# Last stage of a gated two-layer block: written out in a skewed order over seven sequences, with host-side weight layouts and part of gamma and beta on GpSimd

## The chip, the cores and the metric

One core of a Trainium2 chip runs the whole program. The metric is the device time of one execution in microseconds (us); several executions are given by their median. The engines are TensorE (PE, whose weight loads are PEld), VectorE (DVE), ScalarE (ACT), GpSimd (POOL) and SyncE (SP, which only issues DMAs here). They run independently and hand work over by semaphores; each goes through its own instructions strictly in order.

## What is computed

Eight sequences of 256 tokens with 256 channels go through two layers, each an attention over a context and a feed-forward part, all added to a residual stream. Cut to what matters:

```python
x = x + tanh(g_xattn[0]) * L0_xattn(layernorm(x), ctx, mask, ...)   # softmax attention
x = x + tanh(g_ffn[0])   * L0_ffn(layernorm(x), ...)                # top-8 of 32 experts
x = x + tanh(g_xattn[1]) * L1_xattn(layernorm(x), ctx, ...)         # linear attention
x = x + tanh(g_ffn[1])   * L1_ffn(layernorm(x), ...)                # ternary weights

# L1_xattn: q = x@Wq.T; gate = sigmoid(x@Wg.T+bg); phi(t) = where(t>0, t+1, exp(t))
#   attn = phi(q) @ kv_summary / (phi(q).k_sum + eps);  out = (attn*gate) @ Wo.T
# L1_ffn: bitlinear(layernorm(gelu(bitlinear(x, w1, b1)), gamma, beta), w2, b2)
#   bitlinear rounds each token to 255 levels of its largest absolute value and
#   each weight to -1, 0 or 1 times the mean absolute weight
```

The last two lines of the sum are the stage that the change rewrites. Its hidden width is 1024.

## The kernel before, in words

`program` runs four parts one after the other: `setup`, `attention` (first attention), `experts` (first feed-forward) and `tail` (the whole second layer). Between parts all engines meet at a barrier. The residual stream of all eight sequences lies in SBUF as `x_all` from `experts` on; the summaries of the second attention (`kv_all`, `ksum_all`) were made in `attention`.

`tail` takes one sequence b at a time, as two tiles of 128 tokens (n = 0, 1, the halves). Helpers, each run by one engine:

- Linear attention. DVE `norm_stats` and POOL `norm_scale` make mean and 1/sqrt(variance), DVE `normalise` makes xn; PE `turn_x` transposes, ACT `copy_x` moves it to SBUF; PE `project` makes queries and gates; ACT `exps` makes exp, relu and tanh; DVE `feature_map` combines exp and relu into phi (line 1618). POOL `sequence_summary` puts the sequence's summary into `kvd`; PE `attend`; DVE `divide`; PE `turn_attended`; DVE `gate` (1640); PE `project_out`; DVE `add_linear` (1644) adds to the stream.
- Feed-forward. DVE `feed_stats` and POOL `feed_scale`; DVE `scale_y` (1660 to 1674) normalises and scales by 127 over the largest value; ACT `round_y`, PE `turn_y`, ACT `copy_y`; PE `widen` multiplies by w1 into four PSUM banks; DVE `bias` (1679) scales and adds b1, one instruction of 1024 columns per half; ACT `gelu` with the row sum; DVE `centre` (1685, 1687) subtracts the mean and multiplies by gamma; ACT `square` sums squares; POOL `hidden_scale` makes 1/sqrt; DVE `scale_h` (1696 to 1705) multiplies by it, adds beta, and finds the largest value and its reciprocal; ACT `round_h` (1567, 1569), PE `turn_h` (1482), ACT `copy_h` (1573), PE `narrow` (1488); DVE `add_feed` (1709, 1712) adds w2's result and b2 to the stream. SP sends the sequence out.

The order is a software pipeline: `pipeline` runs two or three partial steps, then a hardware loop over the sequences, then partial steps. In one pass i of the loop an engine does the front of sequence i, the attention's back half of i-1 and the feed-forward of i-2; on DVE the last additions are those of i-3. So the feed-forward of one sequence, from statistics to rounding, stands within a single pass of each engine.

```python
if feed:
    bias(i - 2, 1)
    centre(i - 2, 0)
    centre(i - 2, 1)
    scale_h(i - 2, 0)
    scale_h(i - 2, 1)
```

Ahead of it `tail` transposes the weights: PE turns Wq, Wg, Wo (1398) and the two quantised feed-forward matrices (1406, 1411), ACT copies them out (1520 to 1530), and POOL issues five DMAs for the biases, gamma and beta (1756, 1758) before its first `norm_scale`. `experts` loads these weights, quantises them on DVE (1163 to 1167) between its own work, and transposes the router weights on PE (955).

Of the kernel before, what the change touches and what calls it, by code (L numbers as in the profile page):

```python
# [25 lines left out]
F32 = mybir.dt.float32  # L26
# [38 lines left out]
GH = 4  # L65
# [54 lines left out]
def setup(nc, a, w, ps):  # L120

    with ExitStack() as stack:
# [11 lines left out]
        rows_in = m.sem("rows_in")  # L134
# [81 lines left out]
def attention(nc, a, w, ps, kparts_dram, qparts_dram, x1_dram):  # L216
# [20 lines left out]
    with ExitStack() as stack:  # L237
# [37 lines left out]
        x1_out = m.sem("x1_out")  # L275
# [540 lines left out]
def experts(nc, a, w, ps, x1_dram, wT_dram):  # L816
# [9 lines left out]
    with ExitStack() as stack:  # L826
# [6 lines left out]
        rw_nat = m.sb("rw_nat", [E, D], F32)  # L833
# [22 lines left out]
        wmean = m.sb("wmean", [P, 2], F32)  # L856
        winv = m.sb("winv", [P, 2], F32)
# [8 lines left out]
        FEED = ((flat(w["f1_nat"]), flat(w["f1_q"])), (flat(w["f2_nat"]), flat(w["f2_q"])))  # L866
# [10 lines left out]
        rwT_ready = m.sem("rwT_ready")  # L877
        rwT_copied = m.sem("rwT_copied")
# [44 lines left out]
        with nc.Block() as block:  # L923
            @block.sync
            def _(sp):
# [26 lines left out]
            def _(pe):  # L952
                pe.wait_ge(rw_in, 16)
                for kt in range(KT):
                    mm = pe.transpose(bank(2)[:, kt * E:(kt + 1) * E], rw_nat[:, kt * P:(kt + 1) * P], eye[0:E, 0:E])
                mm.then_inc(rwT_ready, 1)

# [19 lines left out]
                pe.wait_ge(rwT_copied, 1)  # L977
# [106 lines left out]
            def _(dve):  # L1084
# [163 lines left out]
def tail(nc, a, w, ps, out):  # L1248

    x_all, eye, passed = w["x_all"], w["eye"], w["passed"]  # L1250
    nat, mats_in = w["t_nat"], w["mats_in"]
    f1_q, f2_q, wmean_127 = w["f1_q"], w["f2_q"], w["wmean_127"]
# [4 lines left out]
    def bank_b(i):  # L1257
        return bank(i).bitcast(BF16)

    def flat(t):  # L1260
        return t[:, :, :].rearrange("p a b -> p (a b)")

    with ExitStack() as stack:
        m = Pool(nc, stack)
        wq = m.sb("wq1", [P, KT, D], F32)
        wg = m.sb("wg1", [P, KT, D], F32)
        wo = m.sb("wo1", [P, KT, D], F32)
        f1 = m.sb("f1", [P, KT, F], BF16)
# [6 lines left out]
        b2_bc = m.sb("b2_bc", [P, D], F32)  # L1275
        half_pow = m.sb("t_half_pow", [P, ST], F32)


# [10 lines left out]
        mv = m.sb("t_mv", [P, ST, 2], F32)  # L1289
        rstd = m.sb("t_rstd", [P, ST], F32)  # L1290

# [8 lines left out]
        dq = m.sb("dq", [P, ST], F32)  # L1300
        hf = [m.sb(f"hf{n}", [P, F], F32) for n in range(ST)]
        hq = [m.sb(f"hq{n}", [P, F], BF16) for n in range(ST)]
        hqT = [m.sb(f"hqT{n}", [P, F], BF16) for n in range(ST)]
        hg = [m.sb(f"hg{n}", [P, F], F32) for n in range(ST)]
        hsq = m.sb("hsq", [P, F], F32)
# [7 lines left out]
        y = [m.sb(f"y{n}", [P, D], F32) for n in range(ST)]  # L1313

        rows_in = m.sem("t_rows_in")
        bg_in = m.sem("bg_in")
        half_set = m.sem("t_half_set")
        half_bg_done = m.sem("half_bg_done")
        eye_b_done = m.sem("eye_b_done")
        turned = m.sem("t_turned")  # L1320
        mats_done = m.sem("t_mats_done")
        fT_ready = m.sem("fT_ready")

# [18 lines left out]

# [3 lines left out]
        scaled = m.sem("scaled")  # L1346
        yq_done = m.sem("yq_done")
# [4 lines left out]
        gelu_done = m.sem("gelu_done")  # L1352
        h_mean = m.sem("h_mean")
        squared = m.sem("squared")
        h_rstd = m.sem("h_rstd")
        h_step = m.sem("h_step")
        hq_done = m.sem("hq_done")
        hqT_ready = m.sem("hqT_ready")
        hqT_copied = m.sem("hqT_copied")
        y_ready = m.sem("y_ready")  # L1360
        y_step = m.sem("y_step")
        x4_done = m.sem("x4_done")
        sent = m.sem("sent")

        def x_tile(b, n):
            return x_all[:, bass.ds(b * ST + n, 1), :].rearrange("p a d -> p (a d)")

        def x_tiles(b):
            return x_all[:, bass.ds(b * ST, ST), :].rearrange("p n d -> p (n d)")

        def pipeline(e, step, stages):
            for i in range(stages - 1):
                step(i, 0, i + 1)
            with e.Fori(stages - 1, B) as i:
                step(i, 0, stages)
            for n in range(1, stages):
                step(B + n - 1, n, stages)  # L1380

        with nc.Block() as block:
            @block.sync
            def _(sp):
                with sp.Fori(0, B) as b:
                    sp.wait_ge(x4_done, ST * (b + 1))
                    sp.dma_start(out[bass.ds(b, 1)].rearrange("b (n p) d -> p (b n) d", p=P),
                                 x_all[:, bass.ds(b * ST, ST), :]).then_inc(sent, 16)
                sp.wait_ge(sent, 16 * B)

            @block.tensor
            def _(pe):
                pe.wait_ge(mats_in, 16 * 3)
                for i in range(3):
                    for kt in range(KT):
                        for n in range(KT):
                            c = kt * D + n * P
                            mm = pe.transpose(bank(i)[:, c:c + P], nat[:, i, n, kt * P:(kt + 1) * P], eye[:, :])
                    mm.then_inc(turned, 1)
                pe.wait_ge(mats_done, 3)  # L1400

                def turn_feed_weights():
                    pe.wait_ge(eye_b_done, 1)
                    for kt in range(KT):
                        for r in range(W1):
                            mm = pe.transpose(bank_b(4 + kt)[:, r * P:(r + 1) * P], f1_q[:, r, kt * P:(kt + 1) * P], eye_b[:, :])
                        mm.then_inc(fT_ready, 1)
                    for r in range(W1):
                        for n in range(KT):
                            c = (r % 4) * D + n * P  # L1410
# [498 lines left out]
```

## Time and profile before

| | us |
|---|---|
| median of 3 runs | 1580.35 (1578.31 to 1583.19) |
| the profiled execution: its time | 1576.73 |
| the profiled execution: its span | 1574.8 |
| `tail`, from the barrier to the end of the span | 1330.8 to 1574.8 |

| engine | busy us | share of the span |
|---|---|---|
| PE | 1378.5 | 88% |
| DVE | 1014.8 | 64% |
| ACT | 842.9 | 54% |
| POOL | 439.0 | 28% |

The shares are averages over parts with different limits, so they say little about `tail`: there the mean clock that TensorE was granted lies at 0.62 to 0.9 of full speed, and no engine is near 100%. A change in that stage has to be read from its own rows. In the rows below a time in brackets is how long the engine sat idle before the instruction, with what ended the wait.

### The profile page before, as it was taken

The page shows a single profiled execution, that of the slowest core. Times are in us where ns is not written, and L with a number is a line of the kernel's source. Part 1 is how long each engine was busy: PE and PEld are TensorE (multiplying, and loading weights), DVE is VectorE, ACT ScalarE, POOL GpSimd, SP SyncE. Part 2 cuts the span into 40 slices and gives each one's busy share as a digit, 9 for nine tenths or more (in the row PEclk, how much of TensorE's full clock was granted, in tenths as well). Part 3 has the DMA queues.
Part 4 walks back from the last instruction along what each step waited for, and adds up shares of the span by engine and source line. Part 5 has one row for each costly group of instructions (what it writes and reads, how often), then busy time and mean ns, then how long its engine had stood idle before and what let it go on. Part 6 is the DMA issues. An engine that isn't in the chain of part 4 may idle for free. (4 is left out here: it accounts for less than half of the span.)

```text
span 1574.8 us, 26191 instructions
## 1 busy us (share of the span) xinstructions
PE 1378.5 (88%) x9888; PEld 983.8 (62%) x9896; DVE 1014.8 (64%) x1810; ACT 842.9 (54%) x1176; POOL 439.0 (28%) x443
## 2 busy tenths in 40 slices
PE   3999999999999999999993699999799997666553
PEld 3747557476584764846642588888688886444432
DVE  4586695876958768587685444434545454587875
ACT  3493773947839468395591243433233333556664
POOL 1032121311213112221102154545345454111210
PEclk9999999999999999999996599999999999867775
DMA  7836819459095490863804364453252532000000
GB/s 209 285 143 195 298 43 290 161 170 322 16 297 181 136 336 22 275 218 95 307 2 141 91 150 113 96 129 81 71 140 70 140 71 82 2 13 7 7 14 14
DMA packets 112845, 213.80 MB, mean 136 GB/s; under 512 B 43368, under 2 KB 82192, under 8 KB 110704
## 3 DMA queue, kind: packets, MB, share of 16 engines
q1 hardware_dynamic: 111312, 208.21, 43.2%
q0 software_dynamic: 1440, 4.33, 0.9%
q8 instruction: 61, 1.00, 0.3%
q14 instruction: 32, 0.26, 0.0%
HBM read 147.20 MB, written 65.31 MB: 135 GB/s over the span
## 5 line engine op out<-in xcount | busy, mean ns | idle before, releaser
L572 ACT ACTIVATE probs<-ps 128x1024 f32<-128x1024 f32 (+1 forms) x416 | 413.9, 1027 | 33.1 <-PE ps L464 33.1
L719 DVE TENSOR_SCALAR probs<-probs,prob_max 128x1024 f32<-128x1024 f32 (+1 forms) x416 | 335.8, 821 | 70.0 <-ACT probs L572 64.5
L479 PE MATMUL ps<-probs,vaug 128*32 128x256 f32 (+1 forms) x3328 | 264.2, 391 | 8.9 <-DVE probs L719 8.6
L1197 DVE TENSOR_TENSOR hu<-sg,wb 128x512 f32<-128x512 f32 x96 | 99.4, 1035 | 203.8 <-ACT sg L1075 195.0
L464 PEld LDWEIGHTS ps<-qstk,kstk 64*128 64x128 f32 (+1 forms) x1664 | 120.1, 180 | 165.1 <-ACT probs L572 116.1
L464 PE MATMUL ps<-qstk,kstk 64*128 64x256 f32 (+1 forms) x1664 | 205.4, 327 | 2.5 <-ACT probs L572 2.5
L1242 POOL TENSOR_TENSOR h_lo<-hw,h_hi 128x512 fp32r<-128x512 f32 x96 | 125.4, 1307 | 223.8 <-ACT h_hi L1077 223.8
L1077 ACT CAST h_hi<-hw 128x512 fp32r<-128x512 f32 x96 | 59.6, 621 | 200.1 <-DVE hw L1201 200.1
L540 ACT ACTIVATE ek<-ps 128x256 f32<-128x256 f32 (+1 forms) x104 | 39.8, 383 | 162.2 <-PE ps L384 162.2
L992 PE MATMUL ps<-whi_d,h_hi 128*128 128x256 f32 x392 | 111.9, 285 | 6.2 <-POOL h_lo L1242 6.2
L479 PEld LDWEIGHTS ps<-probs,vaug 128*32 128x32 f32 (+1 forms) x3328 | 66.3, 108 | 72.1 <-DVE probs L719 21.9
L992 PE MATMUL ps<-whi_d,h_lo 128*128 128x256 f32 x392 | 110.8, 283 | 0.0
L992 PE MATMUL ps<-wlo_d,h_hi 128*128 128x256 f32 x392 | 110.8, 283 | 0.0
L424 PE MATMUL ps<-ctx,phi 128*128 128x257 f32 (+1 forms) x416 | 108.8, 384 | 0.0
L663 DVE TENSOR_TENSOR vaug<-ps,bv_bc 128x256 f32<-128x256 f32 (+1 forms) x104 | 42.6, 410 | 94.1 <-ACT rk L541 93.2
L1075 ACT ACTIVATE sg<-ps 128x512 f32<-128x512 f32 x96 | 57.3, 597 | 76.9 <-PE ps L992 76.8
L795 POOL CAST ctxT_hi<-ctxT_raw 128x400 fp32r<-128x400 f32 (+1 forms) x56 | 30.4, 547 | 235.4 <-DMA ctxT_raw<-ctxT 169.7
L384 PE MATMUL ps<-wvk_hi,ctxT_hi 128*128 128x512 f32 (+1 forms) x208 | 91.4, 440 | 0.0
L424 PEld LDWEIGHTS ps<-ctx,phi 128*128 128x128 f32 (+1 forms) x416 | 77.4, 189 | 15.7
L992 PE MATMUL ps<-e_xnT_hi,whi_g 128*128 128x512 f32 x192 | 77.5, 403 | 9.4 <-DVE ps L1186 9.4
L992 PEld LDWEIGHTS ps<-whi_d,h_hi 128*128 128x128 f32 x392 | 74.9, 191 | 15.4 <-POOL h_lo L1242 10.8
L801 POOL TENSOR_TENSOR ctxT_lo<-ctxT_raw,ctxT_hi 128x400 fp32r<-128x400 f32 (+1 forms) x56 | 64.5, 1152 | 64.1 <-DVE probs L719 64.1
(246 smaller groups left out, 2777.6 us busy)
## 6 DMA issues: line engine op xcount, KB each, us to landing
kstk<-kparts SPq DMA_DIRECT2D x16, 3202.0 KB, 11.9
kparts<-kpart SPq DMA_DIRECT2D x64, 400.5 KB, 5.4
kparts<-kpart SPq DMA_DIRECT2D x64, 400.0 KB, 5.9
wb<-wT_rows SPq DMA_DIRECT2D x34, 384.0 KB, 5.4
ctxT_raw<-ctxT SPq DMA_DIRECT2D x16, 800.5 KB, 8.3
ctx<-ctx SPq DMA_DIRECT2D x8, 1536.0 KB
wb<-wT_rows SPq DMA_DIRECT2D x34, 256.0 KB, 4.8
qstk<-qparts SPq DMA_DIRECT2D x16, 512.0 KB, 4.9
```

The lines of the kernel that those rows point to most:

```text
L384: mm = pe.matmul(out, lhs(x, kt), rhs(y, kt), start=(n == 0), stop=(n == 3 * KT - 1))
L424: mm = pe.matmul(bank(6 + i, D + 1), phi[0:n, t % 3, i * P:(i + 1) * P], ctx[0:n, t, :], start=(t == 0), stop=(t == NT - 1))
L464: mm = pe.matmul(ps[0:n, c:c + S], kstk[rows, h // 2, t * P:t * P + n], qstk[rows, h // 2, :], start=True, stop=True)
L479: mm = pe.matmul(ps[32 * j:32 * j + 32, c:c + S], vaug[0:n, t, h * VW:h * VW + 32], probs[0:n, u % PROBS, COL[j]:COL[j] + S], start=(t == ...
L572: act.activation(probs[0:n, u % PROBS, :], ps[0:n, c:c + 2 * BANK], ACT.Exp).then_inc(exp_done, 1)
L719: dve.tensor_scalar(probs[0:n, u % PROBS, :], probs[0:n, u % PROBS, :], PROB_MIN, w["prob_max"][0:n, c:c + 1], ALU.max, ALU.min).then_inc( ...
L801: pool.tensor_tensor(lo_t[:, kt, c:c + n], raw_t[:, kt, c:c + n], hi_t[:, kt, c:c + n].bitcast(F32), ALU.subtract).then_inc(next_lo, 1)
L992: mm = pe.matmul(out, x, y, start=start and n == 0, stop=(n == len(pairs) - 1), skip_group_check=not start)
L1075: act.activation(sg[:, s % 2, :], bank(s % 2), ACT.Silu).then_inc(silu_done, 1)
L1077: act.copy(h_hi[s % 2][:, :], hw[:, s % 2, :]).then_inc(hhi_done, 1)
L1197: dve.tensor_tensor(hu[:, :], sg[:, s % 2, :], wb[p][:, s // 2, (s % 2) * BLK:(s % 2 + 1) * BLK], ALU.mult).then_inc(weighted, 1)
L1242: pool.tensor_tensor(h_lo[s % 2][:, :], hw[:, s % 2, :], h_hi[s % 2][:, :].bitcast(F32), ALU.subtract).then_inc(h_ready, 1)
```

## The change

`experts` and `tail` are changed; `setup` and `attention` only hand two semaphores on. The weights come from the host already transposed (`layouts`), into the tiles where they are used; the router's too. Two small bias loads and the scaling of `half_bg` and `b2_bc` move into `experts`; b1, gamma and beta are loaded by SP at the start of `tail`. In `tail` the loop is gone: every engine's instructions for 14 steps are written out, with a fixed order in each step, and a sequence passes through seven steps (i to i-6). The hidden layer's work is divided anew: DVE `normalise_h` subtracts the mean and multiplies by 1/sqrt in one instruction of one tensor and two scalars; POOL `gamma_h` multiplies by gamma, for both halves; beta is added by POOL (`beta_h`) for half 0 and by DVE (`shift_h`) for half 1; `limit_h` finds the largest value. `widen` works in pieces of 512 columns over a ring of three PSUM banks, and `bias` too, four per sequence. b2, times the tanh gate, is added to the stream by POOL (`add_bias`), so `add_feed` is one instruction per half; the factors 127, tanh and 1/2 are folded into other constants. Queries and gates, the transposed x and y, and the two halves' last product now share banks, with the waits that this needs.

```diff
--- before.py
+++ after.py
-                sp.dma_start(rw_nat[:, :], a["L0_ffn_router_w"]).then_inc(rw_in, 16)
+                sp.dma_start(rw[:, :, :], a["rwT"].rearrange("(k p) e -> p k e", p=P)).then_inc(rw_in, 16)
...
+                sp.dma_start(w["half_bg"][:, :], a["bg1"]).then_inc(w["t_bias_in"], 16)
+                sp.dma_start(w["b2_bc"][:, :], rows_of(a["L1_ffn_b2"])).then_inc(w["t_bias_in"], 16)
...
                 dve.memset(ones[:, :], 1.0)
+                dve.memset(gains[:, 0:1], 1.0)
+                dve.tensor_copy(gains[:, 1:2], w["tanh_g"][:, 3:4])
+                dve.wait_ge(w["t_bias_in"], 16 * 2)
+                dve.tensor_scalar(w["half_bg"][:, :], w["half_bg"][:, :], 0.5, None, ALU.mult)
+                dve.tensor_scalar(w["b2_bc"][:, :], w["b2_bc"][:, :], w["tanh_g"][:, 3:4], None, ALU.mult)
...
-            pe.wait_ge(mats_in, 16 * 3)
-            for i in range(3):
...
-                    mm.then_inc(turned, 1)
...
+                def widen(b, c):
+                    n, g = c // HCH, CH * b + c
...
+                    if g >= RING:
+                        pe.wait_ge(biased, g - RING + 1)
+                    for kt in range(KT):
+                        mm = pe.matmul(bank(4 + g % RING), yqT[:, kt * S + n * P:kt * S + (n + 1) * P],
+                                       f1[:, kt, (c % HCH) * BANK:(c % HCH + 1) * BANK], start=(kt == 0), stop=(kt == KT - 1))
+                    mm.then_inc(h_ready, 1)
...
+                    dve.scalar_tensor_tensor(hf[n][:, r], bank(4 + g % RING), dq[b % 2][:, n:n + 1], b1_bc[:, r], ALU.mult, ALU.add
...
-                    dve.scalar_tensor_tensor(hg[n][:, :], hf[n][:, :], neg_mean[n][:, 0:1], gam_bc[:, :], ALU.add, ALU.mult
...
-                    dve.scalar_tensor_tensor(h, h, hrstd[n][:, 0:1], bet_bc[:, :], ALU.mult, ALU.add).then_inc(h_step, 1)
...
+                def normalise_h(b, n):
+                    dve.wait_ge(h_rstd[n], 2 * b + 2)
+                    if b > 0:
+                        dve.wait_ge(hq_done[n], 2 * b)
+                    dve.tensor_scalar(hz[n][:, :], hf[n][:, :], neg_mean[n][:, 0:1], hrstd[n][:, 0:1], ALU.add, ALU.mult
+                                      ).then_inc(z_done[n], 1)
+
+                def shift_h(b, n):
+                    dve.wait_ge(gam_done[n], b + 1)
...
+                    dve.tensor_tensor(hz[n][:, :], hz[n][:, :], bet_bc[:, :], ALU.add).then_inc(bet_done[n], 1)
...
-                    dve.scalar_tensor_tensor(y[n][:, :], bank(5 + 2 * n, D), hdq[n][:, 0:1], b2_bc[:, :], ALU.mult, ALU.add
...
+                    dve.scalar_tensor_tensor(x_tile(b, n), y_bank, hdq[n][:, 0:1], x_tile(b, n), ALU.mult, ALU.add
...
+                for i in range(STEPS):
+                    if live(i - 6):
+                        limit_h(i - 6, 1)
+                    if live(i):
+                        norm_stats(i)
...
-                for dst, src in ((b1_bc, "L1_ffn_b1"), (gam_bc, "L1_ffn_gamma"), (bet_bc, "L1_ffn_beta"), (b2_bc, "L1_ffn_b2")):
-                    pool.dma_start(dst[:, :], rows_of(a[src])).then_inc(rows_in, 16)
...
+                def gamma_h(b, n):
+                    pool.wait_ge(z_done[n], b + 1)
...
+                    pool.tensor_tensor(hz[n][:, :], hz[n][:, :], gam_bc[:, :], ALU.mult).then_inc(gam_done[n], 1)
...
+                def add_bias(b):
+                    pool.wait_ge(f_step, 6 * b + 2)
+                    pool.tensor_tensor(x_all[:, b * ST:(b + 1) * ST, :], x_all[:, b * ST:(b + 1) * ST, :],
...
+            "rwT": v["L0_ffn_router_w"].T, "wq1T": v["L1_xattn_Wq"].T, "wg1T": v["L1_xattn_Wg"].T, "wo1T": v["L1_xattn_Wo"].T,
+            "bg1": v["L1_xattn_bg"].reshape(KT, P).T, "f1T": v["L1_ffn_w1"].T, "f2T": v["L1_ffn_w2"].T}
```

How the orders stand. VectorE, the hidden layer of one sequence before (hf, hg: the halves' hidden values; hmax their largest; line numbers are those of the kernel before):

```order
L1679 SCALAR_TENSOR_TENSOR hf0<-ps,dq,b1_bc 128x1024
L1640 SCALAR_TENSOR_TENSOR at<-eg,ps 128x512
L1679 SCALAR_TENSOR_TENSOR hf1<-ps,dq,b1_bc 128x1024
L1685 TENSOR_SCALAR neg_mean0<-hsum0 128x1
L1687 SCALAR_TENSOR_TENSOR hg0<-hf0,neg_mean0,t_gam 128x1024
L1685 TENSOR_SCALAR neg_mean1<-hsum1 128x1
L1687 SCALAR_TENSOR_TENSOR hg1<-hf1,neg_mean1,t_gam 128x1024
L1696 SCALAR_TENSOR_TENSOR hg0<-hg0,hrstd0,t_bet 128x1024
L1698 TENSOR_REDUCE hmax0<-hg0 128x1
```

VectorE in the changed kernel, the middle of a full step (its own line numbers; hz: normalised hidden values, yn: the normalised input of the feed-forward):

```order
L1656 BN_AGGR mv3<-st3 128x2 x2
L1697 TENSOR_SCALAR hz1<-hf1,neg_mean1,hrstd1 128x1024
L1691 TENSOR_SCALAR neg_mean0<-hsum0 128x1
L1686 SCALAR_TENSOR_TENSOR hf1<-ps,dq1,b1_bc 128x512
L1663 TENSOR_SCALAR yn<-x_all,mv3,rstd3 128x256 x2
```

The end of the same step and the start of the next:

```order
L1675 TENSOR_SCALAR yn<-yn,qs 128x256 x2
L1704 TENSOR_TENSOR hz1<-hz1,t_bet 128x1024
L1612 TENSOR_SCALAR t_xn<-x_all,t_mv0,t_rstd0 128x256 x2
L1697 TENSOR_SCALAR hz0<-hf0,neg_mean0,hrstd0 128x1024
L1686 SCALAR_TENSOR_TENSOR hf1<-ps,dq1,b1_bc 128x512
L1618 SCALAR_TENSOR_TENSOR t_phi<-eq,t_phi 128x512
L1709 TENSOR_REDUCE hmax1<-hz1 128x1
```

So bias, mean, normalisation and limit of one half no longer follow each other: attention work of later sequences stands between them, and the two gamma instructions are gone from VectorE.

GpSimd before, in the steps after its loop:

```order
L1781 TENSOR_SCALAR mv3<-mv3 128x2
L1783 TENSOR_TENSOR rstd3<-mv3,t_half_pow 128x2
L1788 TENSOR_SCALAR hvar0<-hvar0 128x1
L1790 TENSOR_TENSOR hrstd0<-hvar0,t_half_pow 128x1
L1788 TENSOR_SCALAR hvar1<-hvar1 128x1
L1790 TENSOR_TENSOR hrstd1<-hvar1,t_half_pow 128x1
```

and in the changed kernel, from one multiplication by gamma to the next of the other half:

```order
L1811 TENSOR_TENSOR hz0<-hz0,t_gam 128x1024
L1781 COPY t_kvd<-kv_all 128x2x128
L1782 TENSOR_TENSOR t_kvd<-heads_eye,ksum_all 128x2x8
L1817 TENSOR_TENSOR hz0<-hz0,t_bet 128x1024
L1803 TENSOR_SCALAR hvar1<-hvar1 128x1
L1805 TENSOR_TENSOR hrstd1<-hvar1,t_half_pow 128x1
L1797 TENSOR_TENSOR x_all<-x_all,b2_bc 128x512
L1773 TENSOR_SCALAR t_mv1<-t_mv1 128x2
L1775 TENSOR_TENSOR t_rstd1<-t_mv1,t_half_pow 128x2
L1791 TENSOR_SCALAR mv3<-mv3 128x2
L1793 TENSOR_TENSOR rstd3<-mv3,t_half_pow 128x2
L1811 TENSOR_TENSOR hz1<-hz1,t_gam 128x1024
```

Four wide instructions per sequence are new on GpSimd, in one queue with the small ones; the copy of the summary (1781) waits for PE's `attend` of the sequence before, and `beta_h` (1817) stands behind it.

## Rows read from the trace of the kernel before

**Rows 1.** Windows: stretches of the stage; us long, then each engine's busy us (instructions).

```profile
core 0: us, PE busy (x) PEld busy (x) DVE busy (x) ACT busy (x) POOL busy (x), PEclk, DMA share, GB/s
1325.00:1355.80 30.80, 19.86 (x116) 16.52 (x116) 10.08 (x27) 11.14 (x18) 7.09 (x15) 0.89 0.16 55
1516.80:1574.80 58.00, 26.45 (x130) 16.38 (x132) 37.84 (x82) 28.91 (x37) 6.71 (x12) 0.62 0.04 14
```

**Rows 2.** Windows: five loop passes, 1382.5 to 1516.8 us, their sums and means.

```profile
sum 134.30, PE 84.29 PEld 59.99 DVE 105.72 ACT 84.12 POOL 24.59; mean PE 16.86 PEld 12.00 DVE 21.14 ACT 16.82 POOL 4.92
```

**Rows 3.** Waits, 1355 to 1575 us: who waited for whom; us in all, times, longest.

```profile
DVE hf L1679 <- PE ps L1475: 18.1, 9, 3.9
...
DVE hg L1696 <- POOL hrstd L1790: 6.3, 8, 0.8
```

**Rows 4.** Timeline of the stage's start: start us, us, engine, instruction, idle before.

```profile
1330.78 0.75 DVE L1604 BATCH_NORM_STATS2 t_st<-x_all 128x6 f32<-128x256 f32 x2 [0.55 <-PEq L923]
...
1333.65 0.54 POOL L1758 DMA_DIRECT2D b_bc<-L_ffn_b  x1
...
1335.30 0.80 DVE L1613 TENSOR_SCALAR t_xn<-x_all,t_mv,t_rstd 128x256 f32<-128x256 f32 x2 [3.37 <-POOL t_rstd L1766]
...
1337.55 3.48 PE L1429 MATMUL ps<-t_xnT,wq 128*128 128x256 f32 x8 [0.68 <-ACT t_xnT L1534]
...
1343.53 0.69 DVE L1618 SCALAR_TENSOR_TENSOR t_phi<-eq,t_phi 128x512 f32<-128x512 f32 x1 [7.35 <-ACT t_phi L1540]
...
1355.17 0.69 DVE L1618 SCALAR_TENSOR_TENSOR t_phi<-eq,t_phi 128x512 f32<-128x512 f32 x1 [2.07 <-ACT t_phi L1540]
```

**Rows 5.** Groups by shape, 1330 to 1575 us, VectorE: busy us, mean ns.

```profile
L1696 DVE SCALAR_TENSOR_TENSOR hg<-hg,hrstd,t_bet 128x1024 f32<-128x1024 f32 x16 | 20.5, 1284 | 6.4 <-POOL hrstd L1790 6.3
L1687 DVE SCALAR_TENSOR_TENSOR hg<-hf,neg_mean,t_gam 128x1024 f32<-128x1024 f32 x16 | 20.5, 1284 | 0.6
...
L1709 DVE SCALAR_TENSOR_TENSOR y<-ps,hdq,b_bc 128x256 f32<-128x256 f32 x16 | 7.7, 481 | 10.8 <-PE ps L1488 10.8
...
L1705 DVE TENSOR_SCALAR hqs<-hqs 128x1 f32<-128x1 f32 x16 | 2.5, 154 | 0.0
```

**Rows 6.** Single lines, whole span: ns min/median/max.

```profile
L719 DVE TENSOR_SCALAR probs<-probs,prob_max x416: 646/753/1482, 67.3 to 823.5; 128x1024 f32<-128x1024 f32 x128, 65x1024 f32<-65x1024 f32 x11
...
L776 POOL TENSOR_TENSOR dl<-dl,gam x8: 1261/1290/1292, 151.4 to 840.9; 128x512 f32<-128x512 f32 x8
...
L1230 POOL TENSOR_TENSOR wlo_g<-raw_g,whi_g x17: 1808/1849/1852, 876.1 to 1308.2; 128x768 fp32r<-128x768 f32 x17
L1230 POOL TENSOR_TENSOR wlo_u<-raw_u,whi_u x17: 1802/2332/2337, 877.9 to 1313.3; 128x768 fp32r<-128x768 f32 x17
...
L1201 DVE TENSOR_TENSOR hw<-hu,ps x96: 686/687/690, 904.4 to 1323.3; 128x512 f32<-128x512 f32 x96
```

**Rows 7.** Timeline of the experts, 1287 to 1292 us, GpSimd, then VectorE.

```profile
1287.28 2.33 POOL L1230 TENSOR_TENSOR wlo_u<-raw_u,whi_u 128x768 fp32r<-128x768 f32 x1
1289.56 1.48 POOL L1242 TENSOR_TENSOR h_lo<-hw,h_hi 128x512 fp32r<-128x512 f32 x1
...
1288.59 1.30 DVE L1163 TENSOR_SCALAR f_nat<-f_nat,winv  x1
1289.92 1.40 DVE L1165 TENSOR_SCALAR f_nat<-f_nat  x1
```

**Rows 8.** Timeline of the end: last half's chain from rounding to the last addition.

```profile
1564.70 1.15 ACT L1567 ACTIVATE hg<-hg,hqs 128x1024 f32<-128x1024 f32 x1
...
1571.06 0.48 DVE L1709 SCALAR_TENSOR_TENSOR y<-ps,hdq,b_bc 128x256 f32<-128x256 f32 x1 [3.27 <-PE ps L1488]
1571.58 0.49 DVE L1712 SCALAR_TENSOR_TENSOR x_all<-y,tanh_g,x_all 128x256 f32<-128x256 f32 x1
```

**Rows 9.** Timeline of the experts' start: PE's second transposition, VectorE's wait for the transposed choice.

```profile
860.59 1.94 PE L964 MATMUL ps<-eye,e_xn 128*128 128x128 f32 x8 [0.78 <-DVE e_xn L1107]
...
893.06 1.76 DVE L1186 MEMSET ps<- 128x2048 f32 x1 [4.62 <-ACT wT L1067]
```

More of the change, by code:

```diff
@@ L1565, in round_h, with scale_h @@
+                    act.activation(hsq[n][:, :], hf[n][:, :], ACT.Square, bias=neg_mean[n][:, 0:1], accum_out=hvar[n][:, :]
+                                   ).then_inc(squared[n], 1)
+                def scale_h(b, n):
+                    act.wait_ge(h_step[n], 4 * b + 4)
+                    act.activation(hz[n][:, :], hz[n][:, :], ACT.Copy, scale=hqs[n][:, 0:1], bias=ROUND).then_inc(hq_done[n], 1)
                 def round_h(b, n):
-                    act.wait_ge(h_step, 6 * (ST * b + n + 1))
@@ L1594, in _ @@
-                pipeline(act, step, 3)
+                    act.wait_ge(hqT_ready[n], b + 1)
+                    if b > 0:
+                        act.wait_ge(y_ready[n], b)
+                    act.copy(hqT[n][:, :], hT_bank).then_inc(hqT_copied[n], 1)
+                for i in range(STEPS):
+                    if live(i - 6):
+                        copy_h(i - 6, 0)
+                    if live(i - 4):
+                        copy_y(i - 4)
+                    if live(i - 5):
+                        gelu(i - 5, 1)
+                    if live(i - 6):
+                        scale_h(i - 6, 1)
+                    if live(i - 5):
+                        square(i - 5, 1)
+                    if live(i - 6):
+                        round_h(i - 6, 1)
+                    if live(i - 4):
+                        gelu(i - 4, 0)
+                    if live(i - 5):
+                        scale_h(i - 5, 0)
+                    if live(i - 2):
+                        copy_x(i - 2)
+                    if live(i - 6):
+                        copy_h(i - 6, 1)
+                    if live(i - 4):
+                        square(i - 4, 0)
+                    if live(i - 5):
+                        round_h(i - 5, 0)
+                    if live(i - 2):
+                        exps(i - 2)
+                    if live(i - 3):
+                        round_y(i - 3)
+                    if live(i - 2):
+                        tanh(i - 2)
@@ new lines, in beta_h @@
+                def beta_h(b, n):
+                    pool.wait_ge(gam_done[n], b + 1)
+                    if b == 0:
+                        pool.wait_ge(rows_in[2], 16)
+                    pool.tensor_tensor(hz[n][:, :], hz[n][:, :], bet_bc[:, :], ALU.add).then_inc(bet_done[n], 1)
+                for i in range(STEPS):
+                    if live(i - 2):
+                        norm_scale(i - 2)
+                    if live(i - 4):
+                        feed_scale(i - 4)
+                    if live(i - 6):
+                        gamma_h(i - 6, 1)
+                    if live(i - 5):
+                        hidden_scale(i - 5, 0)
+                        gamma_h(i - 5, 0)
+                    if live(i - 2):
+                        sequence_summary(i - 2)
+                    if live(i - 5):
+                        beta_h(i - 5, 0)
+                        hidden_scale(i - 5, 1)
+                        add_bias(i - 5)
```

544 lines of the change are left out of this document (252 added, 292 removed).

## The prediction

> **What bounds the kernel now.** The windows come first. The last stage runs from 1330.8 us to the span's end at 1574.8, 244.0 us: some 25 us of opening, six passes of the loop, and a closing of 58.0 us. In neither end is an engine near its limit: the opening's window has PE busy for 19.86 of 30.80 us, the closing's VectorE for 37.84 of 58.00 [rows 1]. Five passes take 134.30 us, 26.86 each, in which VectorE is busy 21.14, PE 16.86, ACT 16.82, GpSimd 4.92 [rows 2]. So VectorE sets the period together with 5.7 us in which it waits, and the waits view says for what: the product by w1 before `bias`, and the root before `scale_h` [rows 3]. It waits because the whole hidden layer of one sequence stands in one pass, each step behind the one just made. The opening then shows what the first sequence waits for: 3.37 us for GpSimd, which issues five DMAs ahead of its first root, and a first feature map that ends at 1344.2 [rows 4].
>
> **The hidden layer on VectorE.** A full step of the changed kernel has the same work as a pass, less the following. Two gamma instructions at 1284 ns [rows 5] give way to two of one tensor and two scalars; the nearest row of that kind and size took 646 ns at its fastest [rows 6], so 2 x 0.64 = 1.28 us less. Two beta instructions at 1284 ns become one of 1024 columns: 1.28 less. The four last additions, 481 ns each [rows 5], become two: 0.96 less. `bias` in four pieces of 512 columns out of PSUM, 687 ns each as the nearest row has it [rows 6], is 2.75 in place of two of 1024 columns at 1.28 like the others: 0.18 more. Three one-column multiplications by 127 at 154 ns [rows 5] go: 0.46 less. That leaves 21.14 - 1.28 - 1.28 - 0.96 + 0.18 - 0.46 = 17.3 us. Bounds of the new instruction are 646 and 1482 ns, the least and the most of that row; I take the least, as the large values there stand beside other engines' work, and cost that apart below.
>
> **What stays of the waits.** Bias, mean, normalisation and limit of one half now stand a good part of a step apart, with attention work of later sequences between. So the waits for PE and GpSimd shown above should go, but for about 0.6 us for PE (three banks for four pieces: the fourth `widen` needs the first `bias` done) and 0.6 for VectorE's own results in the short chains. Both are estimates; their bounds are 0 and the 5.7 of now.
>
> **GpSimd's new work and its price to VectorE.** A multiplication of two tensors took 1.29 us at 512 columns and 1.85 at 768; one line through them gives 2.41 at 1024. The other 768-column row has a median of 2.33, which by the same line gives 3.4 [rows 6]. I take 2.41, since it agrees with two rows that hardly vary. Per sequence GpSimd gets 3 x 2.41 for gamma twice and beta once, and 1.26 for b2: 8.5 us more, 13.4 with its 4.92. Within 22 us this is no bound of its own.
>
> But it can hold VectorE. In the experts two of VectorE's one-source instructions end 0.28 us after the GpSimd instruction that ran beside them, 1.30 and 1.40 us long [rows 7], while instructions with an operand in PSUM stayed at 686 to 690 ns, all 96 of them [rows 6]. I read that as: an instruction of VectorE whose operands all lie in SBUF waits for GpSimd's wide one to end. Where that happens is set by the order. `gamma_h` of half 1 starts when `feed_scale` ends, which also releases `scale_y` on VectorE: its first instruction waits the whole 2.4. `gamma_h` of half 0 starts when `normalise_h` of half 0 ends; behind that stand an addition and a `bias`, both with a PSUM operand, and then the feature map with two SBUF sources, which waits some 1.4. `beta_h` and `add_bias` fall beside PSUM work for most of their length, 0.1 more. Together 3.9. The page "Advanced Engine Details and Errata" of the Trainium skill, on VectorE performance modes, says that the second SBUF port of VectorE is shared with GpSimd, so that two-port instructions and GpSimd's block each other. Rows 7 agree for one-source instructions; by that rule alone the feature map, with two sources, would not wait, which would make the result 8 us lower than the sum here.
>
> **The period** is thus 17.3 + 0.6 + 0.6 + 3.9 = 22.4 us, between 21 and 24 by the bounds of waits and blocking. PE at 16.9 and ACT at 16.8 stay below.
>
> **Opening.** Of the weights' transposition PE and ACT are relieved, but the first sequence waited for GpSimd instead; the three long loads of SP replace GpSimd's five issues and are needed some 27 us later. Of the 3.37 us of wait [rows 4] 2.1 go: the first feature map ends 11.2 us after the start, at 1342.0. From there to the end of step 3 I put 13.4 us; the chain from one feature map to the next took 11.6 before [rows 4], and statistics and `scale_y` come on top. Step 4 (first `widen`, four biases, mean, normalisation) has 11.7 us of VectorE work, 4.8 of waits, since nothing lies between the steps of sequence 0 yet, and ends at 1371.9.
>
> **Steps 5 to 10** are 6 x 22.4 = 134.4, less what is not there: in step 5 the limit and additions (2.6), from step 8 on the statistics (0.9), from 9 the normalisation (1.6), in 10 the feature map and its wait (2.0), and what these remove in the later steps, 9.0 in all: 125.5, to 1497.4. **Steps 11 and 12** have no attention left and GpSimd paces them: 3 x 2.41 + 1.26 + 2 x 0.9 = 10.3 each, plus 3.4 in which it waits for VectorE: 24.0, to 1521.4. **Step 13**: the last limit 1.7, then rounding, transposition, product and addition as at the end of the kernel before, 1564.70 to 1571.06, 6.4 us, and one addition of 0.5 [rows 8]: 8.6. The sending out takes the 2.7 between the last addition and the span's end. The new end is 1532.7, against 1574.8: 42.1 us less. Its profiled execution took 1576.73, so 1534.6; that execution lies 3.6 below the median of the runs, 1580.35, so **1538 us**. Its own range is 1526 to 1552: the period's bounds are 9 us over six steps, opening and closing 5.
>
> **Costed at nothing.** In the experts the router's load by SP is longer, but PE's turn of a sequence waits 0.78 us for `e_xn`, not for the weights [rows 9]; without that cover it costs up to 3 us. The two bias loads and four short VectorE instructions lie in front of a wait of 4.62 us [rows 9]. PE's and ACT's transpositions at the stage's start were beside the wait for GpSimd.
>
> **Rivals.** *Everything is blocked* (0.20): no wide GpSimd instruction runs beside SBUF work of VectorE. For it: both instructions in rows 7 were held. Against: much of VectorE's step reads PSUM. The period becomes 17.3 + 8.5 + 1.2 = 27.0, which is 4.6 more in six steps: 1566. That the skew opens no overlap and the period stays near 26.9 gives the same time and is counted here. *Nothing is blocked* (0.11): the stretched rows have another cause, as other transfers run in the experts. Then 3.9 go from six steps, and 1.4 in step 4: 1513. *Slower* (0.07): GpSimd and VectorE hold each other, so that besides everything being blocked the multiplication takes the 3.4 us of the stretched 768-column row. In six steps it stands three times on the path, and three times in each of the two closing ones: 24 x 1.0 on top of 1566 gives 1590. It decides from 3.0 us on, where 24 x 0.6 uses up the last 14 us of gain. For it speaks `wlo_u`, against it `wlo_g` beside it, with 1849 ns as median [rows 6]. In between, a multiplication of about 3.0 with all blocked gives no change (0.04).
>
> **How the numbers follow.** 0.3%, under 5 us, is about what a measurement of this kernel can tell from no change. My sum has 0.58. Faster by more: 0.58 + 0.20 + 0.11 = 0.89; within it 0.04; slower 0.07. The range reaches down to 1516, which takes in most of what lies between the unblocked case and the forecast, and up to 1566, where everything is blocked; left out are the slower case, no change, and the lower part of the unblocked one, under 0.2.
>
> **What would show it.** Right: feature maps some 22.4 us apart in the middle steps; `normalise_h` near 0.65 us and GpSimd's gamma near 2.4; the first instruction of `scale_y` stretched to over 2 us and the feature map to about 2, with few waits for PE or roots; the first feature map about 11 us after the stage's start; the two steps after the last attention paced by GpSimd; the experts as long as before. Wrong: a period near 27 with GpSimd busy beside a held VectorE; gamma at 3 us or more; VectorE waiting for `widen`, whose three banks would then be too few; or a later start of the stage.

## The result, and the profile after

| | before | changed |
|---|---|---|
| median of 4 runs, us | 1580.53 (1578.31 to 1583.19) | 1537.28 (1536.87 to 1539.37) |
| the profiled execution: its time / its span, us | 1576.73 / 1574.8 | 1537.55 / 1535.6 |
| VectorE busy per pass or full step of the last stage, us | 21.14 of 26.86 | 21.00 of 22.05 |

The ratio is 0.9728, with a 95% interval from 0.9711 to 0.9746. The forecast was 1538 us, and 1534.6 for the profiled execution.

The windows of the changed kernel: first the two steps in which nothing is absent, then the two steps that have no attention left, then pieces of the stage's opening.

```profile
core 0: us, PE busy (x) PEld busy (x) DVE busy (x) ACT busy (x) POOL busy (x), PEclk, DMA share, GB/s
1394.03:1416.33 22.30, 15.61 (x84) 11.52 (x84) 21.06 (x47) 16.77 (x23) 12.55 (x14) 0.81 0.04 13
1416.25:1438.05 21.80, 14.71 (x84) 10.97 (x84) 20.93 (x46) 16.77 (x23) 12.56 (x14) 0.81 0.04 12
1500.62:1524.45 23.83, 13.46 (x71) 7.67 (x69) 16.69 (x33) 18.10 (x24) 18.95 (x14) 0.57 0.07 23
1330.00:1334.00 4.00, 1.28 (x5) 0.91 (x6) 3.32 (x12) 0.81 (x2) 2.59 (x6) 0.50 1.00 341
1334.00:1338.00 4.00, 4.00 (x10) 3.15 (x11) 0.00 (x0) 1.43 (x2) 0.00 (x0) 0.50 0.08 34
1346.00:1350.00 4.00, 3.00 (x10) 1.77 (x8) 1.50 (x3) 0.03 (x1) 0.00 (x0) 0.65 0.00 0
```

VectorE sat idle for 5.7 us of a pass [rows 2]; now it is idle for 1.05 of 22.05 us, the mean of the first two lines. But what fills the rest is not all work. The timeline of VectorE in one step, and behind the last line of dots GpSimd's in the same stretch:

```profile
1406.18 2.77 DVE L1663 TENSOR_SCALAR yn<-x_all,mv,rstd 128x256 f32<-128x256 f32 x2
1408.99 0.69 DVE L1667 TENSOR_REDUCE amax<-yn 128x2 f32<-128x512 f32 x1
...
1412.55 0.81 DVE L1697 TENSOR_SCALAR hz<-hf,neg_mean,hrstd 128x1024 f32<-128x1024 f32 x1
1413.28 0.48 DVE L1719 SCALAR_TENSOR_TENSOR x_all<-ps,hdq,x_all 128x256 f32<-128x256 f32 x1
1413.67 0.74 DVE L1686 SCALAR_TENSOR_TENSOR hf<-ps,dq,b_bc 128x512 f32<-128x512 f32 x1
1414.33 2.00 DVE L1618 SCALAR_TENSOR_TENSOR t_phi<-eq,t_phi 128x512 f32<-128x512 f32 x1
...
1406.12 2.36 POOL L1811 TENSOR_TENSOR hz<-hz,t_gam 128x1024 f32<-128x1024 f32 x1
...
1413.44 2.34 POOL L1811 TENSOR_TENSOR hz<-hz,t_gam 128x1024 f32<-128x1024 f32 x1 [4.05 <-DVE hz L1697]
```

The two instructions of `scale_y` took 2.77 us where GpSimd's gamma of half 1 ran from 1406.12 to 1408.48; undisturbed, as at 1351.60 in the same trace, they take 0.74. The feature map began 0.9 us after gamma of half 0, took 2.00 instead of 0.69 [rows 4], and ended 0.55 us behind it. The two instructions between them, with an operand in PSUM, took their usual 0.48 and 0.74. So VectorE is held 2.03 + 1.31 = 3.3 us per step, and its own work is 21.00 - 3.3 = 17.7.

Terms of the sum, in the profiled executions:

| | forecast, us | measured, us |
|---|---|---|
| stage's start | at 1330.8 | at 1328.7 |
| to the end of the first feature map | 11.2 | 10.7 |
| to the end of step 3 | 13.4 | 16.0 |
| step 4 | 16.5 | 16.6 |
| steps 5 to 10 | 125.5 | 128.6 |
| steps 11 and 12 | 24.0 | 23.8 |
| step 13, and the sending | 8.6 + 2.7 | 8.6 + 2.6 |
| the stage | 201.9 | 206.9 |

Of the 2.1 us by which the stage starts earlier, 1.6 are there at 837 us already, in the first attention, whose work is the same in both kernels: they belong to the executions, not to the change. (The same instruction of that part starts between 834.5 and 838.5 us in the profiles of the ten experiments.) The stage itself became 37.1 us shorter, where 42.1 had been forecast.

### The profile page after: what moved, and what is told of

Same layout as the page of the kernel before. It is cut to its first block and busy times, and to the rows that moved or that the text cites. A ratio compares the mean times of both kernels' runs of the same rounds, so it can differ in the third digit from the quotient of the medians.

```text
span 1535.6 us, 25815 instructions
## 1 busy us (share of the span) xinstructions
PE 1365.9 (89%) x9850; PEld 974.2 (63%) x9850; DVE 1010.7 (66%) x1781; ACT 835.1 (54%) x1168; POOL 498.0 (32%) x470
## 3 DMA queue, kind: packets, MB, share of 16 engines
q8 instruction: 64, 1.05, 0.3%
## 5 line engine op out<-in xcount | busy, mean ns | idle before, releaser
L572 ACT ACTIVATE probs<-ps 128x1024 f32<-128x1024 f32 (+1 forms) x416 | 413.9, 1027 | 33.1 <-PE ps L464 33.1
```

Of the source, the lines that this page charges most:

```text
L572: act.activation(probs[0:n, u % PROBS, :], ps[0:n, c:c + 2 * BANK], ACT.Exp).then_inc(exp_done, 1)
```

## The experiments

Two theories. A: the skewed order brings the gain, by ending VectorE's waits, and the new division between VectorE and GpSimd gives back in held instructions what it takes off. B: the gain is the work taken off VectorE. The first two runs change one of the two each. The diffs are cut: waits, semaphores and slices over all columns are mostly left out.

**Order alone (e1).** In the changed kernel `gamma_h`, `beta_h` and `shift_h` go, and `normalise_h` becomes:

```diff
-dve.tensor_scalar(hz[n], hf[n], neg_mean[n], hrstd[n], ALU.add, ALU.mult)
+dve.scalar_tensor_tensor(hz[n], hf[n], neg_mean[n], gam_bc, ALU.add, ALU.mult)
+dve.scalar_tensor_tensor(hz[n], hz[n], hrstd[n], bet_bc, ALU.mult, ALU.add)
```

> The changed kernel's order, with gamma and beta back on VectorE in the two fused instructions of the kernel before (GpSimd keeps the roots, the summary and b2). Theory A, the order brings the gain and the division between engines gives back in held instructions what it takes off VectorE: a step of 22.3 us loses 2.8 (two of one tensor and two scalars, and the addition of beta) and the 3.4 by which scale_y's first instruction and the feature map are held, and gets four instructions of 1.28, so 21.2 us; six steps and two closing ones that GpSimd no longer paces give about 1527 us. Theory B, the gain is the work taken off VectorE, and the holding is not caused by gamma: 22.3 - 2.8 + 5.1 = 24.6 us a step, about 1551 us.

Measured: 1530.29 us, ratio 0.9669 (0.9652 to 0.9685). VectorE's timeline, two feature maps and the limits of half 1 with which the steps 11 and 13 begin:

```profile
1391.53 0.68 DVE L1618 SCALAR_TENSOR_TENSOR t_phi<-eq,t_phi 128x512 f32<-128x512 f32 x1
...
1412.03 0.68 DVE L1618 SCALAR_TENSOR_TENSOR t_phi<-eq,t_phi 128x512 f32<-128x512 f32 x1
...
1492.99 1.21 DVE L1715 TENSOR_REDUCE hmax<-hz 128x1 f32<-128x1024 f32 x1
...
1517.13 1.21 DVE L1715 TENSOR_REDUCE hmax<-hz 128x1 f32<-128x1024 f32 x1
```

A full step is 20.5 us, with 2.1 us more of VectorE's own work than the changed kernel (19.76 against 17.7) and nothing held: theory A, and faster than the change itself. Of the 6.4 us by which it is shorter than a pass of before, 1.4 are work taken off VectorE (21.14 to 19.76) and 5.0 are idle time. The closing missed: 1517.13 - 1492.99 = 24.1 us for steps 11 and 12, no less than the 23.8 with gamma on GpSimd. Twice VectorE's 1.28 us instruction was held there by GpSimd's addition of b2, to 1.88 and 2.28.

**Division alone (e6).** The kernel before with its loop and order, and the new division:

```diff
-dve.scalar_tensor_tensor(hg[n], hf[n], neg_mean[n], gam_bc, ALU.add, ALU.mult)
-dve.scalar_tensor_tensor(hg[n], hg[n], hrstd[n], bet_bc, ALU.mult, ALU.add)
+dve.tensor_scalar(hg[n], hf[n], neg_mean[n], hrstd[n], ALU.add, ALU.mult)
+pool.tensor_tensor(hg[n], hg[n], gam_bc, ALU.mult)
+pool.tensor_tensor(hg[0], hg[0], bet_bc, ALU.add)
+dve.tensor_tensor(hg[1], hg[1], bet_bc, ALU.add)
```

> The kernel before, its loop and order kept, with the changed kernel's division of the hidden layer: VectorE normalises in one instruction, GpSimd multiplies by gamma and adds beta of half 0, VectorE adds beta of half 1. Theory A: VectorE loses 2.6 us of work per pass, but root, normalisation, gamma and beta (some 7 us on GpSimd) now stand in a chain within one pass, of which about 5 are new waits of VectorE: a pass of about 29 us, 1595 us. Theory B: the 2.6 us of work per pass are gained, 1560 us or less.

Measured: 1634.98 us, ratio 1.0329 (1.0311 to 1.0346), 40 us above the 1595 of theory A. The profiled execution took 1622.99; the 12 us between it and the median are not in the rows. In it feature maps are 31.9 and 33.1 us apart, where 29 was expected. VectorE's timeline of two feature maps and, between them, the hidden layer of one pass:

```profile
1390.86 0.68 DVE L1619 SCALAR_TENSOR_TENSOR t_phi<-eq,t_phi 128x512 f32<-128x512 f32 x1
...
1410.15 0.81 DVE L1691 TENSOR_SCALAR hg<-hf,neg_mean,hrstd 128x1024 f32<-128x1024 f32 x1 [2.00 <-POOL hrstd L1796]
1411.75 2.75 DVE L1691 TENSOR_SCALAR hg<-hf,neg_mean,hrstd 128x1024 f32<-128x1024 f32 x1 [0.79 <-POOL hrstd L1796]
1416.73 1.22 DVE L1702 TENSOR_REDUCE hmax<-hg 128x1 f32<-128x1024 f32 x1 [2.23 <-POOL hg L1805]
...
1419.03 1.23 DVE L1700 TENSOR_TENSOR hg<-hg,t_bet 128x1024 f32<-128x1024 f32 x1 [0.50 <-POOL hg L1802]
...
1422.72 0.68 DVE L1619 SCALAR_TENSOR_TENSOR t_phi<-eq,t_phi 128x512 f32<-128x512 f32 x1
```

The same instructions that the skew surrounds with other work stand here as 5.5 us of waits, and the second normalisation is held for 1.9 more by gamma of the other half. By the ratios the division costs 3.3% (52 us) in the old order and 0.6% (9 us, 0.9728 against 0.9669) in the new one, while the order with the old division, and with the change's loads, host-side layouts, bias pieces, folded factors and b2, brings 3.3%. Theory B has fallen; how much of the 3.3% the order brings without these no run shows.

**What holds VectorE (e2).** GpSimd's gamma on one column only, which leaves the other 1023 unmultiplied:

```diff
-pool.tensor_tensor(hz[n][:, :], hz[n][:, :], gam_bc[:, :], ALU.mult)
+pool.tensor_tensor(hz[n][:, 0:1], hz[n][:, 0:1], gam_bc[:, 0:1], ALU.mult)
```

> The changed kernel with GpSimd's multiplication by gamma cut to one column, so gamma is left out of the other 1023. If that instruction holds VectorE's: scale_y's first instruction falls from 2.4 us to 0.41 and the feature map from 2.0 to 0.69, a step from 22.3 to about 19 us (18.9 and a little waiting for PE), the two closing steps from 23.8 to about 16; 1509 us. If something else stretches them (transfers, the clock): they stay above 1.5 us and a step at 22.

Measured: 1512.41 us, ratio 0.955 (0.9534 to 0.9566). The instruction of `scale_y` by its line, and VectorE's feature maps:

```profile
L1663 DVE TENSOR_SCALAR yn<-x_all,mv,rstd x16: 405/410/415, 1352.6 to 1476.8; 128x256 f32<-128x256 f32 x16
```

```profile
1391.34 0.68 DVE L1618 SCALAR_TENSOR_TENSOR t_phi<-eq,t_phi 128x512 f32<-128x512 f32 x1
...
1410.29 0.68 DVE L1618 SCALAR_TENSOR_TENSOR t_phi<-eq,t_phi 128x512 f32<-128x512 f32 x1
...
1428.52 0.68 DVE L1618 SCALAR_TENSOR_TENSOR t_phi<-eq,t_phi 128x512 f32<-128x512 f32 x1
```

Both are back at their own length, and a step is 19.0 and 18.2 us. It is gamma that held them. One feature map of the eight is not: the last took 2.27 us from 1463.03, beside a beta that ran from 1462.41 to 1464.76. Beta holds as gamma does, where it meets such an instruction. From the limit that opens step 11, at 1481.90, to that of step 13, at 1503.31, it is 21.4 us, not the 16 expected.

**Until when it holds (e9).** Gamma in four pieces, the same work:

```diff
-pool.tensor_tensor(hz[n][:, :], hz[n][:, :], gam_bc[:, :], ALU.mult).then_inc(gam_done[n], 1)
+for r in range(4):
+    c = slice(r * F // 4, (r + 1) * F // 4)
+    ins = pool.tensor_tensor(hz[n][:, c], hz[n][:, c], gam_bc[:, c], ALU.mult)
+ins.then_inc(gam_done[n], 1)
```

> The changed kernel with GpSimd's multiplication by gamma in four pieces of 256 columns (an estimate from the 512 and 768 rows: 0.73 us each, 2.9 in all). If VectorE is held only until the instruction under way ends, it gets in between the pieces: the feature map is held at most 0.7 instead of 1.3 us, scale_y's first instruction takes about 1.1 instead of 2.4, its later ones are held in turn; a step of about 21.5 us, 1532. If it gets in only when GpSimd has nothing more to do: the feature map and scale_y's first instruction grow by 0.5, a step of 23.3, 1543.

Measured: 1526.40 us, ratio 0.9656 (0.9641 to 0.9671): better than the nearer of the two expectations. VectorE's timeline in one step, and behind the dots GpSimd's:

```profile
1400.21 1.56 DVE L1663 TENSOR_SCALAR yn<-x_all,mv,rstd 128x256 f32<-128x256 f32 x2
1401.80 0.69 DVE L1667 TENSOR_REDUCE amax<-yn 128x2 f32<-128x512 f32 x1
1402.52 0.54 DVE L1669 TENSOR_SCALAR amax<-amax 128x2 f32<-128x2 f32 x1
...
1407.51 1.07 DVE L1618 SCALAR_TENSOR_TENSOR t_phi<-eq,t_phi 128x512 f32<-128x512 f32 x1
...
1427.79 1.07 DVE L1618 SCALAR_TENSOR_TENSOR t_phi<-eq,t_phi 128x512 f32<-128x512 f32 x1
...
1400.15 2.89 POOL L1813 TENSOR_TENSOR hz<-hz,t_gam 128x256 f32<-128x256 f32 x4
...
1406.62 3.23 POOL L1813 TENSOR_TENSOR hz<-hz,t_gam 128x256 f32<-128x256 f32 x4 [2.55 <-DVE hz L1697]
```

An instruction of VectorE gets in at the end of the piece under way: the first piece ends at 1400.88, the first instruction of `scale_y` at 1401.03; the second piece of the other half ends at 1408.03, the feature map at 1408.58. Held time per step falls from 3.3 to (1.56 - 0.74) + (0.54 - 0.17) + (1.07 - 0.69) = 1.6 us, and the next feature map comes 20.3 us later, although gamma itself takes 2.89 instead of 2.36. The expectation had reckoned with more of `scale_y`'s later instructions held in turn; the reduction took its 0.69.

**Half of beta (e7).** The kernel of e1 with beta of half 0 on GpSimd again:

```diff
-dve.scalar_tensor_tensor(hz[0], hz[0], hrstd[0], bet_bc, ALU.mult, ALU.add)
+dve.tensor_scalar(hz[0], hz[0], hrstd[0], None, ALU.mult)
+pool.tensor_tensor(hz[0], hz[0], bet_bc, ALU.add)
```

> As e1, but beta of half 0 on GpSimd again, at its place behind the summary, where VectorE mostly reads PSUM or reduces; VectorE scales half 0 in one instruction of one source. If only instructions whose operands all lie in SBUF are held, and reductions not: beta costs VectorE nothing, and the 1.28 us instruction becomes one of about 0.8: a step of 20.5 us becomes 20.0, and 1530.3 us about 1527, less what a beta of 2.36 us costs in the two closing steps (1528). If every wide GpSimd instruction holds VectorE: 1.5 us more a step, about 1537.

Measured: 1530.12 us, ratio 0.9675 (0.9662 to 0.9689), that of e1 within the intervals. Steps are 20.2 to 20.3 us: the 0.5 us saved came back in part as a wait of 0.36 for `widen`. In the full steps VectorE was not held by beta; the last feature map, in a step in which GpSimd has no summary to copy ahead of beta, met it and was. The timeline shows that pair first, by engine, and then GpSimd held in its turn:

```profile
1470.11 2.35 POOL L1826 TENSOR_TENSOR hz<-hz,t_bet 128x1024 f32<-128x1024 f32 x1 [2.98 <-DVE hz L1704]
...
1471.00 2.01 DVE L1618 SCALAR_TENSOR_TENSOR t_phi<-eq,t_phi 128x512 f32<-128x512 f32 x1
...
1401.45 1.05 POOL L1800 TENSOR_SCALAR mv<-mv 128x2 f32<-128x2 f32 x1 [1.63 <-DVE mv L1656]
1402.59 1.74 POOL L1802 TENSOR_TENSOR rstd<-mv,t_half_pow 128x2 f32<-128x2 f32 x1
...
1401.18 1.25 DVE L1700 SCALAR_TENSOR_TENSOR hz<-hf,neg_mean,t_gam 128x1024 f32<-128x1024 f32 x1
...
1402.47 1.28 DVE L1706 SCALAR_TENSOR_TENSOR hz<-hz,hrstd,t_bet 128x1024 f32<-128x1024 f32 x1
```

The two GpSimd instructions take 0.22 and 0.71 us undisturbed (at 1350.54 in the changed kernel); each ended 0.1 to 0.6 us behind one of VectorE's with two operands in SBUF.

**The opening (e4).** The kernel before, its five loads on SP's queue:

```diff
-pool.dma_start(dst[:, :], rows_of(a[src])).then_inc(rows_in, 16)
+sp.dma_start(dst[:, :], rows_of(a[src])).then_inc(rows_in, 16)
```

> The kernel before with the five loads of biases, gamma and beta issued by SP instead of GpSimd, nothing else. If GpSimd's issues delay the first root, as the 3.37 us wait says: the first feature map ends about 2 us earlier after the stage's start, 1578 us. If the transposition of the weights on PE is what the first projection waits for: no change, 1580.5 us.

Measured: 1578.89 us, ratio 0.9976 (0.9964 to 0.9987). The first feature map ends 11.2 us after the stage's start (1329.86), against 13.4 before. But the profile does not keep the 2.2 us:

```profile
1340.38 0.69 DVE L1622 SCALAR_TENSOR_TENSOR t_phi<-eq,t_phi 128x512 f32<-128x512 f32 x1 [7.23 <-ACT t_phi L1544]
...
1347.56 3.78 PE L1460 MATMUL ps<-wo,at 128*128 128x256 f32 x8 [0.86 <-DVE at L1644]
...
1354.70 0.69 DVE L1622 SCALAR_TENSOR_TENSOR t_phi<-eq,t_phi 128x512 f32<-128x512 f32 x1 [2.49 <-ACT t_phi L1544]
```

The output projection takes 3.78 us, and the second feature map starts 24.8 us after the stage's start, 24.4 before [rows 4]. In the kernel before the same projection took 1.99 us; but in e6, where the opening has the same instructions and PE the same gaps, it took 3.33, PE's timelines of the two one after the other:

```profile
1350.24 1.99 PE L1456 MATMUL ps<-wo,at 128*128 128x256 f32 x8 [0.86 <-DVE at L1640]
...
1352.19 3.33 PE L1457 MATMUL ps<-wo,at 128*128 128x256 f32 x8 [0.86 <-DVE at L1641]
```

Where the ratio's 0.24% lies is not seen in these rows and stays open.

**PE without gaps (e8).** The changed kernel with transpositions whose result nobody reads, in the first sequence only, 12 ahead of `turn_x`, 6 ahead of `attend`, 6 of `turn_attended` and 4 of `project_out`:

```diff
+def keep_busy(count):
+    for _ in range(count):
+        pe.transpose(bank(4, P), eye[:, :], eye[:, :])
```

> The changed kernel with 28 transpositions of the unit matrix on PE into a free bank, 12 at the stage's start and the rest in the gaps of the first sequence's attention; their result is not used. If the removed transposition of the weights kept TensorE at its higher clock, whose loss made the first query projection 3.78 us and the first output projection 3.42 us (1.99 each at full clock): both fall to about 2, and the first addition of the attention comes 3 us earlier, 1534 us. If the clock there does not depend on what PE did before: no gain, and the fillers delay, 1537 to 1539.

Measured: 1535.56 us, ratio 0.9706 (0.9693 to 0.9719). In the profile the stage became 3.4 us shorter, 1534.2 - 1330.7 = 203.5 against 206.9; by the ratios it is 0.2%, with intervals that overlap. PE's timeline and the windows of this run, to be read beside those of the changed kernel above:

```profile
1335.27 2.00 PE L1393 MATMUL ps<-t_xnT,wq 128*128 128x256 f32 x8 [0.68 <-ACT t_xnT L1520]
...
1344.09 1.99 PE L1439 MATMUL ps<-wo,at 128*128 128x256 f32 x8 [0.34 <-DVE at L1654]
```

```profile
1330.00:1334.00 4.00, 2.86 (x13) 2.49 (x14) 3.05 (x12) 0.00 (x0) 1.96 (x6) 0.57 0.57 138
1334.00:1338.00 4.00, 3.33 (x17) 2.78 (x18) 1.42 (x6) 2.57 (x4) 0.73 (x1) 1.00 0.64 255
1346.00:1350.00 4.00, 2.39 (x13) 1.91 (x13) 2.45 (x7) 0.58 (x1) 0.93 (x2) 1.00 0.00 0
```

**Together (e10, e11, e12).** The edits of e7 and e8 in one kernel, those of e9 and e8, and with eight pieces in place of four:

```diff
-for r in range(4):
-    c = slice(r * F // 4, (r + 1) * F // 4)
+for r in range(8):
+    c = slice(r * F // 8, (r + 1) * F // 8)
```

> e7 and e8 together. If both do what is expected of them, their gains add up, as they lie in different stretches: 1524 to 1525 us; if the fillers bring nothing, as e7.

> The changed kernel with gamma in four pieces (e9) and PE kept busy through the first sequence's attention (e8). The two gains lie in different stretches and add up: 1526.4 less the 3.4 us that the stage became shorter by in e8, 1523 us. If one takes away what the other lives on, 1526.

> As e11 with gamma in eight pieces of 128 columns, an estimated 0.44 us each from the four's 0.72, so 3.5 us in all instead of 2.9. If each of VectorE's instructions is held only to the end of the piece under way: scale_y's first instructions fall from 0.82 to about 0.65 us each and the feature map from 0.92 to 0.8, but more of the later instructions fall beside gamma; a step loses 0.4 us, 1520. If the longer gamma delays the second root and the addition of beta behind it: 1523 or more.

Measured: 1527.82 us, 0.9663 (0.965 to 0.9676); 1524.28, 0.9642 (0.9629 to 0.9656); 1525.08, 0.9645 (0.9632 to 0.9658). The fillers bring about 2 us in the first two, by the ratios to e7 and e9, not the 3.4 expected, and the intervals overlap, so even the 2 us are not clear of the noise. The four pieces with them have the lowest median of the kernels that leave nothing out, 13 us below the change. Eight pieces bring nothing over four. By line, the first two instructions of `scale_y` fall from a mean of 715 to 510 ns, 3.3 us in the stage, and 1.2 more are saved on other held instructions; but gamma as a whole grows, and so do VectorE's waits for gamma itself (4.9 to 6.1 us in the stage), for the beta behind it (2.8 to 4.7) and for the roots (0.7 to 2.1), 4.5 us together. So the 1520 us were not reached. Of the eight:

```profile
L1825 POOL TENSOR_TENSOR hz<-hz,t_gam 128x128 f32<-128x128 f32 x128 | 57.5, 487 | 10.7 <-DVE hz L1709 10.7
```

and of the four:

```profile
L1825 POOL TENSOR_TENSOR hz<-hz,t_gam 128x256 f32<-128x256 f32 x64 | 47.8, 776 | 19.1 <-DVE hz L1709 19.1
```

## Why the prediction held, and where it did not

- **The period** was forecast as 22.4 us and is 22.05 in the two full steps. Its parts are there too: VectorE's work 17.3 and 17.7, waits 1.2 and 1.05, held time 3.9 and 3.3. Normalisation took 0.78 to 0.81 us undisturbed rather than the 0.646 of [rows 6], so the lower bound was taken too low by 0.3 per step, and the holding too high by 0.6.
- **Which instructions are held** was read from two one-source instructions [rows 7] and extended to the feature map, with two sources in SBUF. It holds: 2.00 for 0.69. The port rule that the prediction named from the Trainium skill ("Advanced Engine Details and Errata", VectorE performance modes) it read as one for one-source instructions, by which the feature map would have gone free; the measurement decides against so narrow a reading. What the rule says of both sides, that they block each other, the trace of the beta run shows (1.74 for 0.71 us on GpSimd). The prediction's own wording, every instruction whose operands all lie in SBUF, was too wide: over SBUF, reductions were not held (the next point), nor were one-column instructions (0.14 us for the negated mean, 7 of 7 beside a beta).
- **"Everything is blocked"** did not come: GpSimd's beta and b2 ran beside operands in PSUM and beside reductions. The 16 instructions of the limit take 1204 to 1220 ns, the one at 1481.72 among them, which lies wholly within a beta from 1481.32 to 1484.01.
- **The step that failed** is the end of step 3, 13.4 forecast and 16.0 measured, and with it that the transpositions' removal from PE was costed at nothing. The clock was missing from it: PE was idle from 1325.6 to 1332.05 and then ran at a granted clock of 0.50, the lower of its two levels (1.2 GHz), the first query projection taking 3.78 us; the output projection after further gaps took 3.42. In all five profiles of the new order without fillers the output projection took 3.21 to 3.62 us, in all four with them 1.99, and in e8 the term fell from 16.0 to 14.1; the 0.7 us above the forecast stay open. But the transposition did not protect the kernel before by itself: with it in place the query projection had taken 3.48 [rows 4], and the output projection took 3.78 in e4 and 3.33 in e6. So the 11.6 us from one feature map to the next, from which the term was built, was one favourable execution; in e6 it was 13.3. PE's gaps open the way to the lower clock, as filling them shows, but they do not settle it: before and in e6 those ahead of the output projection are the same (1.86, 0.7 and 0.86 us), and what made the difference no row shows.
- **Steps 5 to 10**: the full step was right, but 9.0 us were taken off for absent instructions and 6 x 22.05 - 128.6 = 3.7 came. Where `norm_stats` is gone, `divide` waits 0.65 us for `attend` in its place, which the sum did not ask for.
- **Steps 11 and 12**: 24.0 and 23.8, but not by the reason given. GpSimd does not pace them alone: VectorE waits 6.5 us there for its gamma, beta and roots, but with gamma and beta taken off it they took 24.1, and with gamma alone left out 21.4. No engine is busy for more than 18.95 of 23.83 us; the chain goes through all of them, and which other link would shorten it was not tried.
- The profiled execution's 1537.55 against 1534.6 is thus made of -2.1 for the earlier start and +5.0 in the stage. The median hit 1538 because the profiled execution of before lay 3.6 us under its median, while that of the changed kernel lay at its own. That three errors of +5.0, -2.1 and some -4 us cancel to less than 1 is luck.

## What to carry to other kernels

Where the engine that sets the period waits for a chain that it started itself, lay that chain out over several open pieces of work first; moving its instructions to a free engine without that made this kernel 3% slower. Price a moved instruction at both engines: here it held VectorE for 3.3 us a step and relieved it of 2.1, until it was cut into pieces; and then it stands at 0.9656 against 0.9669 with all of it on VectorE, within the intervals. After a reorder, look for new gaps of PE ahead of long products.

## What the runs showed of the hardware

- A tensor-by-tensor instruction of GpSimd takes 2.35 us at 1024 columns and 0.72 at 256, and VectorE's instructions beside it wait for its end, by 0.4 to 2.0 us: those seen held have one or two sources, 2 to 1024 columns, and all operands in SBUF. Reductions over SBUF (1.20 to 1.22 us), one-column instructions (0.14) and instructions with an operand in PSUM (0.48 and 0.74) kept their length.
- A held instruction gets in when the GpSimd instruction under way ends, not when its queue is empty: one of 1024 columns cut into four brought the held time from 3.3 to 1.6 us a step.
- It goes both ways: GpSimd's two-column instructions went from 0.22 and 0.71 to 1.05 and 1.74 us beside VectorE's 1.25 and 1.28 us instructions.
- After an idle stretch of 6.4 us PE ran the first projections at a granted clock of 0.50; 28 transpositions without use, 5.0 us of PE time, brought them to 2.00 and the stage, in the profile, to 3.4 us less.
